# The routing's wide one-hot waits for a tile's rows to land

### What does this kernel compute?

```python
def _graph_conv(h, s, d, W, b, norm_src, norm_dst):
    h = h * norm_src
    m = jax.ops.segment_sum(h[s], d, num_segments=N)
    m = m * norm_dst
    return m @ W + b
...
    h = jnp.einsum('nd,od->no', x, W) + b
    msgs = edge_weight[:, None] * h[edge_src]
    agg = jax.ops.segment_sum(msgs, edge_dst, num_segments=N_NODES)
    return jax.nn.relu(agg)
```

### Which lines change?

One more wait ahead of each wide one-hot. In step c DVE waits until the rows of tile c-2 have landed, the tile that it adds in the step after.

```diff
                                 n = route_column(t, c, k)
                                 if not first or slot_used(k):
                                     dve.wait_ge(routed.handle, routed.at(slot_free(t, c, k)))
+                                if not (first and c < 2):
+                                    dve.wait_ge(gathered[(c - 2) % U].handle, gathered[(c - 2) % U].at(t * 16 + 16 * ((c - 2) // U + 1)))
                                 dve.tensor_scalar(tile_hots[slot_of[k]], space["tiles_h"][:, :], tile_of[:, bass.ds(first_column + n, 1)], None,
                                                   ALU.is_equal).then_inc(tile_hot_set.handle, 1)
```

### What does the profiler show before the change?

One profiled execution on the slowest core, in us unless ns is written; L12 is line 12 of the kernel. 1 busy time (PEld: TensorE's weight loads), 2 busy tenths in 40 slices (PEclk: granted clock), 3 DMA queues, 4 the chain that ended last, 5 costly groups with the idle time before them and its releaser, 6 DMA issues. The chain is left out here.

```text
span 13371.9 us, 289043 instructions
## 1 busy us (share of the span) xinstructions
PE 9948.8 (74%) x54305; PEld 6376.5 (48%) x54306; DVE 8755.6 (65%) x34040; ACT 4342.2 (32%) x15653; POOL 8590.0 (64%) x8833
## 2 busy tenths in 40 slices
PE   4645555558888888688888855777777588888887
PEld 4423333334444444444444423555555366666666
DVE  5566656666555556666666666777777667777777
ACT  0000000014444444333333322333333156666653
POOL 0067777756777777377777743777777167777750
PEclk9855555559999999799999976888988588888889
DMA  0133333322222222122222211222223234444430
GB/s 22 42 92 80 80 80 80 80 79 77 75 75 75 75 75 75 42 53 53 53 53 53 53 38 38 54 54 54 54 54 53 42 101 108 108 108 107 108 78 19
DMA packets 622431, 903.90 MB, mean 68 GB/s; under 512 B 309405, under 2 KB 448957, under 8 KB 622132
## 3 DMA queue, kind: packets, MB, share of 16 engines
q0 software_dynamic: 367040, 816.32, 24.5%
q1 hardware_dynamic: 255348, 87.11, 2.6%
HBM read 845.50 MB, written 59.83 MB: 68 GB/s over the span
## 5 line engine op out<-in xcount | busy, mean ns | idle before, releaser
L1395 DVE TENSOR_TENSOR sums<-sums,bank 128x128 f32 (+3 forms) x8800 | 2772.5, 315 | 3099.3 <-PE bank L1275 2853.2
L1184 POOL DMA_INDIRECT conv_got<-rows_conv,conv_record x3520 | 3486.6, 990 | 1286.2 <-issue 980.1
L1275 PE MATMUL bank<-conv_got,conv_hot 128*128 128x128 bf16 (+1 forms) x10560 | 1451.9, 261 | 1076.7 <-issue 543.8
L1184 POOL DMA_INDIRECT cos_got<-rows_cos,cos_record x1760 | 1667.8, 948 | 822.0 <-issue 498.4
L1184 POOL DMA_INDIRECT msg_got<-rows_msg,msg_record x1760 | 1696.3, 964 | 673.2 <-issue 516.2
L1184 POOL DMA_INDIRECT gat_got<-rows_gat,gat_record x1760 | 1677.0, 953 | 542.9 <-issue 423.9
L1275 PEld LDWEIGHTS bank<-conv_got,conv_hot 128*128 128x128 bf16 x10560 | 769.8, 110 | 1912.8 <-issue 880.7
L1275 PE MATMUL bank<-gat_got,gat_hot 128*128 128x260 f32 x3520 | 1361.6, 474 | 35.8 <-DVE gat_got L1384 5.4
L1248 PE MATMUL bank<-sums,cos_hotT 128*128 x3520 | 950.7, 357 | 385.4 <-ACT cos_hotT L1437 269.5
L1275 PE MATMUL bank<-msg_got,msg_hot 128*128 128x128 f32 x3520 | 849.7, 323 | 266.3 <-DVE msg_hot L1343 163.3
L1459 ACT ACTIVATE gat_got<-gat_got 128x64 f32<-128x64 f32 x3520 | 1024.6, 341 | 0.0
(11 more groups left out here) (351 smaller groups left out, 20470.0 us busy)
## 6 DMA issues: line engine op xcount, KB each, us to landing
conv_got<-rows_conv,conv_record POOLq DMA_INDIRECT x3520
msg_got<-rows_msg,msg_record POOLq DMA_INDIRECT x1760
cos_got<-rows_cos,cos_record POOLq DMA_INDIRECT x1760
gat_got<-rows_gat,gat_record POOLq DMA_INDIRECT x1760
rows_gat<-gat_rows_rows SPq DMA_DIRECT2D x98, 130.0 KB, 2.0
rows_conv<-first_part SPq DMA_DIRECT2D x14, 672.0 KB, 4.4
conv_record<-records_dst SPq DMA_DIRECT2D x440, 16.0 KB
rows_cos<-cos_rows_rows SPq DMA_DIRECT2D x98, 65.0 KB, 1.9
```

What stands on the lines that cost most here:

```text
L1184: pool.indirect_dma_start(out=got[:, s, 0:width], out_offset=None, in_=rows, in_offset=bass.IndirectOffsetOnAxis(ap=record[s // HU][:, s % ...
L1275: ins = pe.matmul(bank[banks[s % len(banks)]][:, 0:right.shape[-1]], left, right, start=i == 0, stop=i == split - 1, skip_group_check=spli ...
L1395: dve.tensor_tensor(row, row, bank[banks[s % len(banks)]][:, 0:row.shape[-1]].unsqueeze(1), ALU.add).then_inc(added.handle, 1)
```

### What were the times without the change?

| | |
|---|---|
| time, median of 3 | 13377.32 us (13375.16 to 13381.02) |
| profiled execution | 13374.05 us, its span 13371.9 us |
| TensorE matmuls busy | 9948.8 us (74%) |
| DVE busy | 8755.6 us (65%) |
| GpSimd (POOL) busy | 8590.0 us (64%) |
| ScalarE busy | 4342.2 us (32%) |
| wide one-hots (L1328), three groups | 1100 + 330 + 330 |

### Faster or slower?

Change in run time: +0.15%.

The kernel took 13396.49 us, median of 20 runs (13391.79 to 13401.05), against 13376.65 us for the kernel before in the runs beside it: a ratio of 1.0015, 95% interval 1.0008 to 1.0022. That is 20 us or 0.15% more. The profiled span is 13393.4 us, against 13371.9 before.

A forecast was written before the change was run, and what follows sets the result against it. GpSimd's gathers were taken to bound the kernel in both walks. The conv walk's 0 to +50 us and the message walk's 40 to 80 us, with nothing added on TensorE's path, made about +70 us: 13445 us, range 13350 to 13530.

The forecast's parts named there:

- The bound: Second convolution's and message walks: GpSimd's gathers bound the kernel; 1760 conv gathers with issue make 2.35 ms.
- The law of the stretch: Both walks: a gather ends 0.12 us after a late-starting one-hot, so it loses the offset less about 0.16 us.
- The main cause: Message walk: its one-hots sit well now and, pushed later, lose some 0.05 to 0.1 us more each.
- The size: Both walks together: about +70 us, for a kernel time of 13445 us; slower by over 0.2% had chance 0.58.
- the conv term: Conv walk: DVE starts 0.39 us after a gather's start or 0.05 later; the walk changes by 0 to +50 us.
- The message term: Message walk: 770 one-hots pushed later lose 0.05 to 0.1 us more each, 40 to 80 us.
- The conv walk's balance: Conv walk: one-hots lose 0.16 to 0.22 us on average with the wait, against 0.17 before.
- The way to the other side: If DVE starts within 0.25 us of a gather's start, conv gives back some 80 us, message stays: 13300 us.

### Why was the prediction right in direction and too high in size?

In this part, the offset is the time from a gather's start to the start of the wide one-hot beside it, and the loss is a gather's time beyond 0.945 us, about what it takes undisturbed.

**The bound: right.** It was said that GpSimd's gathers bound both walks, so only what a wide one-hot does to a gather counts. Measured: the gathers' losses changed by -9 us in the conv walk and +34 in the message walk, +25 in sum, and the kernel by +20; GpSimd waited 0.3 us per walk for products.

**The law of the stretch: right.** It was said that a one-hot which starts late in a gather holds it until 0.12 us past its own end. In the trace after, 733 conv gathers with a one-hot 0.25 to 0.45 us behind their start ended 0.118 us (median) after it. The Trainium skill bears on this in "SBUF — State Buffer", section "SBUF: two separate sides": GpSimd and some DVE operations share a port pair as an exclusive lock, held for the whole instruction. Its section "A bandwidth-pool intuition that's wrong (but worth ruling out)" gives, for a DMA issued by GpSimd beside a copy on DVE, a measured wait until about 115 ns past DVE's end. This trace agrees on the time, 118 ns. It does not show a lock for the whole of a gather: one-hots that start 0 to 0.2 us after a gather's start run for 0.68 us and leave it at 0.955 us (conv) or 0.976 us (message) on average.

**The main cause: right.** The change took the message walk's one-hots from where they cost little (646 of 770 started 0 to 0.2 us after a gather's start) to where they hold the gather (520 of 770 at 0.2 to 0.5 us). The message gather rose from 964 to 983 ns, 34 us in all, and that is what made the kernel slower. It is the offset and not the waiting: a delay of 0.2 us with no wait for rows, in the message walk alone, gave 985 ns and a kernel 34 us slower; and the wait in the conv walk alone, where most of the waiting is, made the kernel 17 us faster.

**The size: wrong, in both terms.** A sum of about +70 us was forecast, from 0 to +50 for the conv walk and 40 to 80 for the message walk; the terms measured -9 and +34. The result, +0.15%, lies in the class "within 0.2%", which had been given a chance of 0.2, against 0.58 for slower by more than that.

The step that failed in the conv term put DVE's start at 0.39 us after a gather's start, from a single row of TensorE, with up to 0.05 us on top, and so a loss of 0.2 to 0.28 us for most one-hots. Measured, the median offset was 0.32 us, and the 795 one-hots at 0.2 to 0.5 us lost 0.18 us each. Over all 990 that is 0.15 us each against 0.16 before, not 0.16 to 0.22. The trace of the kernel before would have told: there the conv walk has 722 multiplies of TensorE whose idle time ended with a landing, and they start 0.355 us (median) after a gather's start; the row that was read lies in their upper quarter, which begins at 0.386. Nor did the 0.05 us come on top: where one landing released both, DVE started 0.01 us ahead of TensorE.

The message term, 0.05 to 0.1 us for each of 770 one-hots, had no working behind it; an offset of 0.39 us would by the prediction's own law have made it 0.23 us each, some 177 us. Measured were an offset of 0.23 us (median) and 0.044 us more than before, 34 us in all. That this term ended only 6 us below its range is luck, since no offset had been worked out for it. Rows land sooner in this walk, which goes with its smaller offset: by the semaphores in the trace before, a message gather's rows were in 1.58 us (median) after its end, a conv gather's 1.69.

**The conv walk's balance: nearly even, as forecast, but on the other side.** It had been said to lose about as much per one-hot as before, or more. Before, 746 one-hots started ahead of a gather and cost 134 us; after, 795 started 0.2 to 0.5 us behind one and cost 146 us; the other one-hots cost 24 us before and 3 after. The large gain that such a wait could bring went there: from one hold to the other. The 9 us left over in this trace are near the scatter of this walk, which lost 151 to 161 us in three traces without the wait; with the wait in this walk alone the kernel gained 17 us.

**The way to the other side: half right.** It was said that the kernel ends faster if DVE starts within 0.25 us of a gather's start. In the conv walk three quarters started later than 0.257 us. A gain was there: with the one-hots cut in two, so that a half started at the same landing ends before the gather can be held, both walks' gathers took 956 and 957 ns and the kernel 13220.1 us against 13367.18, 147 us less. That run also put a wait ahead of each second half, so the share of the cut alone is not shown.

### What carries over to other kernels?

Where GpSimd's gathers bound a stage, look at each long DVE operation against the gather's start and end, not at DVE's busy share: the same 0.68 us cost from nothing to 0.47 us (the longest gather of the kernel before took 1.412 us). A wait that ties two engines together fixes that offset for every tile, for good or ill, so read the offset from many rows before it is tied, not from one (0.355 us over 722 rows here, against 0.39 in the row that was taken); and a shorter operation may fit where no offset of the long one is free.

### What had not been expected of the hardware

A one-hot that starts ahead of a gather can hold it too, and for longer. In the conv walk of the kernel before, 443 one-hots started 0.1 to 0.6 us ahead of a gather; the gather ended 0.82 us (median) after the one-hot, as if 0.82 us of its work only began there, and it lost up to 0.445 us. One-hots that started 0.2 to 0.5 us behind a gather's start cost it at most 0.325 us.

The border of this early hold is sharp. In the same walk all 43 one-hots that started 0.08 to 0.1 us ahead held the gather, for 0.46 us each, and none of the 230 that started less than 0.07 us ahead did (0.001 us each). So a shift of some 0.02 us decides between the whole loss and none.

A gather that is not held at its start can still be held later, near 0.83 us (0.945 - 0.12) after it, by a one-hot that is still running then. A one-hot of 0.68 us that starts from 0.07 us ahead of a gather to 0.15 us behind its start misses both holds: it cost 0.002 us on average in the conv walk (335 cases) and 0.016 in the message walk (536). Why the gather passes a one-hot that began less than 0.07 us ahead of it, and is held by one that began 0.08 us ahead, no run here shows.
